# Moving the next stage's first loads behind the last row's maxima, and loading expert weights one expert per iteration

**Profile.** The page is one execution under the profiler, slowest core; times in us unless marked ns, Lnnn a source line. Parts: engine busy times, 40 slices in busy tenths (PEclk is TensorE's granted clock), DMA queues, the critical chain, the costliest instruction groups (busy, mean ns, idle before and its releaser), DMA issues. The chain is left out here.

```text
span 1347.9 us, 23552 instructions
## 1 busy us (share of the span) xinstructions
PE 1173.8 (87%) x6708; PEld 799.3 (59%) x6709; DVE 781.7 (58%) x1839; ACT 570.2 (42%) x882; POOL 434.7 (32%) x374
## 2 busy tenths in 40 slices
PE   4599999999999885798888996784999999999885
PEld 3354555555555434687777875452666666666553
DVE  4577787787777733687787774531222222222487
ACT  3066676767667671232222222221333333333353
POOL 4043544446444344412332110377100000000575
PEclk8588999999999996899899998787999999999897
DMA  7945967969679823243223000473121221112454
GB/s 151 113 69 114 149 124 132 158 129 139 131 130 162 221 54 121 93 125 108 81 87 99 16 16 32 138 279 124 52 65 62 66 62 62 62 63 69 121 174 140
DMA packets 89131, 144.63 MB, mean 107 GB/s; under 512 B 13616, under 2 KB 53680, under 8 KB 87616
## 3 DMA queue, kind: packets, MB, share of 16 engines
q1 hardware_dynamic: 78880, 107.32, 37.0%
q0 software_dynamic: 10208, 36.78, 8.7%
HBM read 65.94 MB, written 44.30 MB: 82 GB/s over the span
## 5 line engine op out<-in xcount | busy, mean ns | idle before, releaser
L621 DVE TENSOR_REDUCE mx<-ps_ring 128x1 f32<-128x512 f32 x512 | 325.5, 685 | 100.6 <-PE ps_ring L477 96.3
L577 ACT ACTIVATE probs<-ps_sc 128x1024 f32<-128x1024 f32 x256 | 255.2, 1025 | 160.4 <-PE ps_sc L455 98.2
L477 PE MATMUL ps_ring<-km,qm 48*128 48x512 f32 x512 | 205.7, 482 | 26.6 <-DMA km<-qkhi 17.3
L1661 PE MATMUL ps_up<-expert_w,xT 128*128 (+1 forms) x416 | 201.7, 608 | 12.2 <-ACT xT L1717 12.2
L1677 PE MATMUL ps_y<-expert_w,hT 128*128 (+1 forms) x832 | 201.8, 386 | 3.2 <-ACT hT L1729 3.2
L455 PE MATMUL ps_sc<-qs,ks 64*128 64x256 f32 x1024 | 170.4, 308 | 20.5 <-DMA qs<-mneg 19.4
L477 PEld LDWEIGHTS ps_ring<-km,qm 48*128 48x128 f32 x512 | 99.3, 196 | 141.4 <-DVE mx L621 77.1
L371 POOL TENSOR_TENSOR probs<-probs,near_exp 128x512 f32<-128x512 f32 x96 | 122.7, 1281 | 155.2 <-ACT probs L577 155.2
L1642 POOL DMA_INDIRECT io<-routed_scratch,slot x64 | 62.5, 976 | 325.2 <-DMA routed_scratch<-yrow 305.6
L1677 PEld LDWEIGHTS ps_y<-expert_w,hT 128*128 128x128 f32 x832 | 153.3, 194 | 21.4 <-ACT hT L1729 3.7
L1813 DVE TENSOR_TENSOR pre<-ps_up,arena 128x512 f32<-128x512 f32 x104 | 71.9, 691 | 148.6 <-PE ps_up L1661 146.0
(11 more groups left out here) (216 smaller groups left out, 1661.0 us busy)
## 6 DMA issues: line engine op xcount, KB each, us to landing
slots_scratch<-zeros POOLq DMA_DIRECT2D x8, 1152.0 KB, 5.6
xrow<-slots_scratch SPq DMA_DIRECT2D x72, 128.0 KB
routed_scratch<-yrow SPq DMA_DIRECT2D x72, 128.0 KB, 1.7
qs<-qkhi SPq DMA_DIRECT2D x64, 128.0 KB, 5.8
ks<-qkhi SPq DMA_DIRECT2D x64, 128.0 KB, 6.6
o_scratch<-oT SPq DMA_DIRECT2D x32, 256.0 KB, 3.4
expert_w<-in_rw_dram POOLq DMA_DIRECT2D x8, 1024.0 KB, 7.1
xS<-in_xT_dram SPq DMA_DIRECT2D x8, 512.0 KB, 3.3
```

The costliest lines, as they stand in the source:

```text
L477: pe.matmul(ps_ring[:, bank, :], qm[side(e):side(e) + SUB + HD, 2 * q + jj, P * qt:P * qt + P], km[side(e):side(e) + SUB + HD, 2 * q + jj, ...
L577: act.activation(probs[:, kt, f, :], ps_sc[:, 2 * f:2 * f + 2, :].rearrange("p a b -> p (a b)"), ACT.Exp).then_inc(exp_done, 1)
L621: dve.tensor_reduce(mx[:, q % 2, c:c + 1], ps_ring[:, bank, :], AX.X, ALU.max, negate=True).then_inc(mx_done, 1)
L1661: m = pe.matmul(ps_up[:, par, :], xT[:, k, :], w1[:, e, k, :], start=k == 0, stop=k == KC - 1)
```

**Timings so far.**

- time, median of 3 runs: 1349.77 us (1349.15 to 1352.27)
- profiled execution: its time, its span: 1349.52 us, 1347.9 us
- mean granted TensorE clock: 0.933 of full
- TensorE matmul busy: 1173.8 us (87%)
- VectorE, ScalarE, GpSimd busy: 781.7, 570.2, 434.7 us
- moved by all transfers: 144.63 MB, mean 107 GB/s

**Task.**

```python
x = layernorm(x + attention(x))          # 16 heads of 16, softmax with ALiBi bias, batch 8, 512 tokens
x = layernorm(x + lora_moe(x))           # base matmul + shared rank 16 + 6 routed rank-16 experts, top 2
x = layernorm(x + linear_attention(x))   # elu+1 features, kv = k^T v per head, y = q kv / (q sum k)
x = layernorm(x + moe(x))                # shared expert + 8 experts (256 -> 512 -> 256, gelu), top 2
```

**Modification.** In attention the next stage's six transfers (the table, four loads of `io` from scratch memory, one of x) keep their order among themselves and move to a point inside the last row: behind the third load of negated maxima and the store of the second head group's output, ahead of the store of the reciprocals and of the last two output stores. In the middle stage the routed experts' weights are loaded one expert (two transfers of 512 KB) per iteration in iterations 2 to 9, and the small tables and the shared expert in iteration 10. The count that TensorE waits for at the start of the expert stage follows from that.

```diff
@@ attention, SyncE
+        def next_stage():
+            sp.dma_start(arena[:, :], a["mid_table"]).then_inc(next_in, 16)
+            heads = o_dram.rearrange("(b c q) (j r) t -> b c (q j) r t", b=B, c=KC, r=VW)[0]
+            inverse = rec_dram.rearrange("b (c h) (o t) -> b c h o t", c=KC, o=1)[0]
+            for c in range(KC):
+                sp.dma_start(io[:, 0, L * c:L * c + L], heads[c][:, 0:HD, :]).then_inc(next_in, 16)
+                sp.dma_start(io[:, 1, L * c:L * c + L], inverse[c].to_broadcast((H // KC, HD, L))).then_inc(next_in, 16)
+            sp.dma_start(io[:, 2, :].rearrange("p (t d) -> p t d", t=KT), a["x"][0].rearrange("(i p) d -> p i d", p=P)).then_inc(next_in, 16)
@@ row(b, first, last)
             o_store(NQ * b + 1)
             if not last:
                 max_stack_loads(b + 1, 1, False)
+            else:
+                next_stage()
             if not first:
                 rec_store(b - 1)
@@ the calls of row
         with sp.Fori(1, B - 1) as b:
             row(b, False, False)
-        sp.dma_start(arena[:, :], a["mid_table"]).then_inc(next_in, 16)
-        heads = o_dram.rearrange("(b c q) (j r) t -> b c (q j) r t", b=B, c=KC, r=VW)[0]
-        inverse = rec_dram.rearrange("b (c h) (o t) -> b c h o t", c=KC, o=1)[0]
-        for c in range(KC):
-            sp.dma_start(io[:, 0, L * c:L * c + L], heads[c][:, 0:HD, :]).then_inc(next_in, 16)
-            sp.dma_start(io[:, 1, L * c:L * c + L], inverse[c].to_broadcast((H // KC, HD, L))).then_inc(next_in, 16)
-        sp.dma_start(io[:, 2, :].rearrange("p (t d) -> p t d", t=KT), a["x"][0].rearrange("(i p) d -> p i d", p=P)).then_inc(next_in, 16)
         row(B - 1, False, True)
@@ middle stage, GpSimd
-            if isinstance(i, int) and i == 3:
+            if isinstance(i, int) and i == 10:
                 for dst, src, s in loads_behind[:4]:
                     pool.dma_start(dst, src).then_inc(s, 16)
-            if not isinstance(i, int):
+            if not isinstance(i, int) or 2 <= i < 2 + E1:
                 for dst, src, s in loads_behind[4:]:
-                    pool.dma_start(dst[:, bass.ds(2 * i - 8, 2)], src[:, bass.ds(2 * i - 8, 2)]).then_inc(s, 16)
+                    pool.dma_start(dst[:, bass.ds(i - 2, 1)], src[:, bass.ds(i - 2, 1)]).then_inc(s, 16)
@@ expert stage, TensorE
-        pe.wait_ge(w_in, 160)
+        pe.wait_ge(w_in, 16 * (2 + 2 * E1))
```

**Forecast.** TensorE was taken to set the pace in attention's last batch row, the only place that bounds: -3.4 (wait) - 1.7 (clock) + 0.5 (tail) + 0 (middle stage) = -4.6 us, from 1349.8 to 1345.2 us, range 1342.0 to 1349.0.

**Effect.** Change in run time: -1.5%.

The changed kernel takes 1332.42 us (median; 1326.69 to 1335.31) beside 1351.02 us for the kernel before in the same comparison: ratio 0.9854, 95% interval 0.9813 to 0.9895, so 1.5% less.

The account below looks back on a forecast made before the run.

Parts of the forecast that it names:

- The wait in the last attention row: Last batch row of attention: TensorE waits for negated maxima queued behind 3840 KB of next-stage loads; moving these saves 3.4 + 1.7 us.
- 3.40 us of waiting: Last attention row: TensorE's idling for the 8 KB copy of the negated maxima, issued at 460.56, received at 470.22; -3.4 us.
- 1.7 us of low clock: Last attention row, stretch behind the wait: granted clock 0.66 over 5 us costs about 1.7 us more; taken off.
- 0.5 us back for the output stores: End of attention: the last but one output store would wait behind the moved loads, ending near 496 to 498; +0.5 us.
- The strongest way to the slower side: End of attention: moved loads drain at 128 to 142 GB/s, last store some 14 us late; about 1359 us; chance slower 0.06.
- the failed step: Middle stage: GpSimd's 16.74 us input wait is harmless, as TensorE consumes the product some 26 us after it is ready; 0.

**Why the forecast was too small.**

**The cause of the measured gain.** Most of the 1.5% comes from the middle stage, from where two GpSimd operations fall in VectorE's program. With two experts' weights (2 MB) issued at the start of each loop iteration, the io loads landed late, and GpSimd's product yT and add xb_A ran just when VectorE did its small gate operations, most of them with two inputs. In the first of the four loop iterations two of these, 0.18 us each otherwise, took 2.35 and 2.39 us, until GpSimd's operation ended. TensorE waited up to 3.07 us for the gated tile (8.5 us in four iterations). Behind three of these waits (2.15 to 3.07 us) it ran for a while at a granted clock of 0.50, the lower of its two levels (1.2 of 2.4 GHz): eight products took 3.58 to 3.78 us, and 1.99 us behind the fourth wait (0.83 us) and in each iteration of the changed kernel. With 1 MB per iteration yT starts 16.3 instead of 20.2 us behind the add before it, mostly beside operations that read PSUM; four iterations fall from 154.0 to 139.6 us. It is shown from both sides. With all 2 MB per iteration kept but issued behind these two operations, the four iterations took 138.1 us and the time fell by 11 us (1352.31 to 1341.27 us). In the changed kernel with the two operations held back to the old place they took 157.3 us, and the time was that of the kernel before (ratio 0.9992). So it is not the bytes or their rate that cost time here, but the moment at which the two operations run.

The Trainium skill, "SBUF — State Buffer", section "SBUF: two separate sides", states that VectorE and GpSimd share a port pair that one instruction holds exclusively, and that a VectorE operation with two SBUF inputs needs it against a GpSimd operation that reads SBUF. This case agrees: the gate operation `pick_all`, with two SBUF inputs, took 2.35 us beside yT; the copy of `hid` from PSUM beside yT took 0.62 us, and the gate operation `logit_B`, with one input in PSUM, 0.17 us.

**The wait in the last attention row: the mechanism right, the close number in part luck.** The forecast took 3.40 us of waiting and 1.7 us of low clock off, and gave 0.5 us back for the output stores queued behind the moved loads. In the profiles of before and after the row became 4.7 us shorter between two loads of negated maxima (16.5 to 11.8), and the end of the stage 0.3 us longer: 4.4 us, against 4.6 us forecast. But this stretch took 17.9 and 19.8 us in two other kernels with the old order (the weights behind the two operations, and the weights alone changed), and 11.8 us in every profile with the new one; the profile that the forecast was read from showed the least of the cost. And the end of the stage came out near the forecast as the difference of two terms that it did not have: the last copy started 1.8 us later, and the stage then ended 1.6 us sooner behind it. Why it ended sooner was not tested. With the moved inputs alone the kernel was 6.0 us faster by its ratio of 0.9956 (interval 0.9928 to 0.9984).

**The strongest way to the slower side: did not happen.** The forecast's slower case had the moved loads drain at 128 to 142 GB/s, so that the last store lands late; they ran at 365 and 256 GB/s, in a stretch where the kernel before moved 1 and 63 GB/s.

**The middle stage: the failed step.** The forecast said that GpSimd's wait for its input is harmless, since TensorE uses the product some 26 us after it is ready, "so less traffic gains nothing". The slack is real, and followed only one edge, from GpSimd's result to its reader. The other edge, from GpSimd's running to VectorE's, was not looked at, although VectorE was busy 123.08 of 154.03 us in these iterations and stood ahead of TensorE's largest wait, that for the gated tile `hid` (8.5 us in four iterations before, 1.5 us after). The term was put at 0; the four iterations gave 14.5 us, the middle stage as a whole 10.9 us, and the weights alone 13 us of median (1352.31 to 1339.25 us).

**What stays open.** The two parts alone, -0.44% and -1.04%, add to -1.48%, near the -1.46% of both, but their intervals are wide. Why the fast executions of one kernel spread over 1.1% was not tried; with the moved inputs alone the four iterations took 158.2 us, where the kernel before took 154.0 us with the same instructions, so a small shift of GpSimd's two operations between executions is a likely part, but that is argued. In that execution the middle stage ahead of its loop also took 80.5 us, against 75.6 us before; its cause stays open. The part of the clock is argued too: behind the last add of the middle stage the same products kept TensorE busy 28.9 us before and 32.0 us after, at a granted clock of 0.81 and 0.73.

**What to carry to other kernels.**

An engine with slack on its results can still cost the path through what it shares while it runs: before an off-path operation is called free, look in the timeline at which instructions of the other engine are longer than their twins at that moment. Group such instructions by shape, and a mean of 726 ns beside others of 190 to 193 ns for the same 32 elements is the sign. Then a transfer is not only on time or late: moving its issue places the work that waits for it, and that can be worth more than its bytes.

**What the runs showed that I had not expected.**

- A VectorE operation of 0.18 us stood for 2.3 us beside a GpSimd operation of 2.35 us that shares no data with it. Casts of 8 elements, with one input, were hit as well: mean 790 ns with the moved inputs alone and 570 ns in the kernel before, against 155 ns in the kernel after. The rows of VectorE show this as busy time, not as waiting; only TensorE's wait for the gated tile `hid` appears as idle.

```profile
L1282 DVE CAST idf_B<-idx_B 128x8 f32<-128x8 uint32 x4 | 3.2, 790 | 0.0
```

```profile
L1282 DVE CAST idf_B<-idx_B 128x8 f32<-128x8 uint32 x4 | 0.6, 155 | 0.0
```

(Groups of VectorE by line and shape in the four iterations: count, busy us, mean ns, idle before; first with the moved inputs alone, then the kernel after.)

- The waits on TensorE cost nearly as much again in clock, 8.3 us less idle and 6.2 us less busy in the four iterations after the change (the waits for `hid` fall by 7.0 us, and one of 1.5 us for another tile of VectorE, `kv_bd`, is gone): the mean granted clock of the four iterations was 0.96 before and 1.00 after, and the product of `hT` took 577 ns on average against 392 ns.
